# Moving two PSUM-to-SBUF copies per row tile from VectorE to ScalarE, and the output stores from GpSimd's queue to ScalarE's

### Which function is being tuned?

```python
xn = layernorm(x)                                  # x: 8 x 4096 x 2048, f32
a = tanh(xn @ Wa.T + ba); b = tanh(xn @ Wb.T + bb) # Wa, Wb: 64 x 2048
h[t] = a[t] * h[t-1] + b[t]                        # scan over the 4096 rows
attn = xn + h @ Wout.T + bout                      # Wout: 2048 x 64
scale = mean(|weight|)                             # weight: 2048 x 2048
w_t = clip(round(weight / scale), -1, 1)
ffn = xn @ (w_t * scale).T + bias
y = x + attn + ffn
```

### What does the change do?

VectorE's two copies of the transposed tile (`xnT` from `ptr`) become two ScalarE copies, which stand in ScalarE's program behind `hsbe`, the last of its work for a tile. The store of each finished output tile is issued by ScalarE ahead of the next tile's tanh, where it waits for both evictions; GpSimd keeps the statistics chains alone. The waits on `s_tr`, `s_ffn`, `s_ev` and `s_st` stay what they were, on other engines.

```diff
--- before.py
+++ after.py
@@ -258,6 +258,12 @@
             scalar.drain()
             scalar.copy(xnT[:, 1024:2048], ptr[:, 1024:2048]).then_inc(s_xnT, 1)
             for k in range(NT):
+                if k >= 1:
+                    scalar.wait_ge(s_ev, 2 * k)
+                    scalar.dma_start(
+                        out=y_d[128 * (k - 1):128 * k, :],
+                        in_=outb[:, ((k - 1) % 2) * D:((k - 1) % 2 + 1) * D]
+                    ).then_inc(s_st[(k - 1) % 2], 16)
                 scalar.wait_ge(s_ab, k + 1)
                 if k >= 1:
                     scalar.wait_ge(s_scan, k)
@@ -283,7 +289,27 @@
                 scalar.drain()
                 scalar.activation(hsbe[0:64, :], hs[:, :], AF.Identity,
                                   bias=0.0, scale=invs64[:, :]).then_inc(s_hsb, 1)
-
+                if k < NT - 1:
+                    j = k + 1
+                    jsl = j % 2
+                    scalar.wait_ge(s_tr, 2 * k + 3)
+                    if k >= 1:
+                        scalar.wait_ge(s_ffn, k)
+                    scalar.drain()
+                    scalar.copy(xnT[:, jsl * D:jsl * D + 1024],
+                                ptr[:, 0:1024]).then_inc(s_xnT, 1)
+                    scalar.wait_ge(s_tr, 2 * k + 4)
+                    scalar.drain()
+                    scalar.copy(xnT[:, jsl * D + 1024:jsl * D + 2048],
+                                ptr[:, 1024:2048]).then_inc(s_xnT, 1)
+
+            scalar.wait_ge(s_ev, 2 * NT)
+            scalar.dma_start(
+                out=y_d[128 * (NT - 1):128 * NT, :],
+                in_=outb[:, ((NT - 1) % 2) * D:((NT - 1) % 2 + 1) * D]
+            ).then_inc(s_st[(NT - 1) % 2], 16)
+            scalar.wait_ge(s_st0, 16 * ((NT + 1) // 2))
+            scalar.wait_ge(s_st1, 16 * (NT // 2))
 
         @block.vector
         def _(vector):
@@ -372,19 +398,6 @@
                 vector.tensor_copy(h_in[:, 0:1], hs[:, TT - 1:TT])
                 if k < NT - 2:
                     sums_sqs(k + 2)
-                if k < NT - 1:
-                    j = k + 1
-                    jsl = j % 2
-                    vector.wait_ge(s_tr, 2 * k + 3)
-                    if k >= 1:
-                        vector.wait_ge(s_ffn, k)
-                    vector.drain()
-                    vector.tensor_copy(xnT[:, jsl * D:jsl * D + 1024],
-                                       ptr[:, 0:1024]).then_inc(s_xnT, 1)
-                    vector.wait_ge(s_tr, 2 * k + 4)
-                    vector.drain()
-                    vector.tensor_copy(xnT[:, jsl * D + 1024:jsl * D + 2048],
-                                       ptr[:, 1024:2048]).then_inc(s_xnT, 1)
                 vector.wait_ge(s_mix, 2 * k + 1)
                 if k >= 2:
                     vector.wait_ge(s_st[ksl], 16 * (k // 2))
@@ -623,14 +636,8 @@
 
             chain(0)
             chain(1)
-            for k in range(NT):
-                if k < NT - 2:
-                    chain(k + 2)
-                ksl = k % 2
-                g.wait_ge(s_ev, 2 * k + 2)
-                g.dma_start(out=y_d[128 * k:128 * (k + 1), :],
-                            in_=outb[:, ksl * D:(ksl + 1) * D]
-                            ).then_inc(s_st[ksl], 16)
+            for k in range(2, NT):
+                chain(k)
             g.wait_ge(s_st0, 16 * ((NT + 1) // 2))
             g.wait_ge(s_st1, 16 * (NT // 2))
 
```

### What did one profiled run look like?

One profiled execution on the slowest core, in us unless ns is written; L12 is line 12 of the kernel. 1 busy time (PEld: TensorE's weight loads), 2 busy tenths in 40 slices (PEclk: granted clock), 3 DMA queues, 4 the chain that ended last, 5 costly groups with the idle time before them and its releaser, 6 DMA issues.

```text
span 752.2 us, 11310 instructions; the slowest of 8 cores (746.1 to 752.2 us)
## 1 busy us (share of the span) xinstructions
PE 592.6 (79%) x3804; PEld 312.7 (42%) x3804; DVE 391.7 (52%) x365; ACT 172.8 (23%) x188; POOL 214.9 (29%) x742
## 2 busy tenths in 40 slices
PE   0121244418999999999999999999999999999995
PEld 0111244404444444444444444444444444444442
DVE  0000299953465555565556655555575656666631
ACT  2285354523111111111111111211111111111110
POOL 1000022634033241413424333333333333333410
PEclk9999999999999999999999999999999999999998
DMA  8979368601322333333232324333333333333212
GB/s 231 327 254 335 114 228 279 221 1 57 113 113 112 113 112 112 113 112 113 113 112 113 112 113 132 132 144 137 129 113 112 113 113 112 113 112 114 112 73 95
DMA packets 17071, 103.02 MB, mean 137 GB/s; under 512 B 4566, under 2 KB 4598, under 8 KB 4598
## 3 DMA queue, kind: packets, MB, share of 16 engines
q1 hardware_dynamic: 9590, 51.96, 21.2%
q0 software_dynamic: 7424, 50.34, 17.8%
HBM read 68.73 MB, written 33.55 MB: 136 GB/s over the span
## 4 chain that ended last, share of the span: by engine, by line
PE 52%; DMA 15%; DVE 13%; DVEq 10%; issue 4%; ACT 2%; SPq 2%; POOLq 1%; ACTq 1%; POOL 0%
PE pffn L514 13%; PE pffn L517 12%; PE pffn L525 12%; PE pffn L529 12%; DMA sx<-x 6%; DVE outb L392 4%; DMA vv<-wf 4%; DVEq L391 2%; DMA sqscr<-wf 2%; DVE wbn L333 2%; DVE sums L345 2%; DVEq L385 2%; DMA wasb<-wb 2%; SPq L171 2%; PE ptr L539 2%
## 5 line engine op out<-in xcount | busy, mean ns | idle before, releaser
L514 PE MATMUL pffn<-w_rhs,xnT 128*128 128x512 bf16 x512 | 196.5, 384 | 23.2 <-DVE outb L392 23.2
L517 PE MATMUL pffn<-w_rhs,xnT 128*128 128x512 bf16 x512 | 196.4, 384 | 0.0
L525 PE MATMUL pffn<-w_rhs,xnT 128*128 128x512 bf16 x512 | 194.0, 379 | 0.0
L529 PE MATMUL pffn<-w_rhs,xnT 128*128 128x512 bf16 x512 | 194.0, 379 | 0.0
L345 DVE TENSOR_REDUCE sums<-sx 128x1 f32<-128x2048 f32 x32 | 73.1, 2286 | 154.1 <-DMA sx<-x 153.8
L275 ACT ACTIVATE xnb<-sx,nmr,yr 128x2048 bf16<-128x2048 f32 x31 | 64.9, 2094 | 125.8 <-POOLq L622 125.7
L514 PEld LDWEIGHTS pffn<-w_rhs,xnT 128*128 128x128 bf16 x512 | 50.5, 99 | 85.9 <-issue 30.5
L265 ACT ACTIVATE sa<-pab 64x128 f32<-64x128 f32 x32 | 8.7, 271 | 329.2 <-PE pab L502 329.2
L588 POOL TENSOR_SCALAR mm_<-sums 128x1 f32<-128x1 f32 x32 | 9.8, 306 | 256.7 <-DVE sqscr L347 248.5
L525 PEld LDWEIGHTS pffn<-w_rhs,xnT 128*128 128x128 bf16 x512 | 50.1, 98 | 60.4
L529 PEld LDWEIGHTS pffn<-w_rhs,xnT 128*128 128x128 bf16 x512 | 50.1, 98 | 60.4
(11 more groups left out here) (101 smaller groups left out, 598.1 us busy)
## 6 DMA issues: line engine op xcount, KB each, us to landing
sx<-x SPq DMA_DIRECT2D x32, 1024.0 KB, 5.5
y<-outb POOLq DMA_DIRECT2D x32, 1024.0 KB, 6.1
outb<-wf POOLq DMA_DIRECT2D x11, 1024.0 KB, 7.0
wtile<-wf SPq DMA_DIRECT2D x8, 1024.0 KB, 11.0
vv<-wf SPq DMA_DIRECT2D x8, 1024.0 KB, 10.2
sqscr<-wf POOLq DMA_DIRECT2D x5, 1024.0 KB, 7.4
wasb<-wa SPq DMA_DIRECT2D x1, 512.0 KB
wosb<-wout SPq DMA_DIRECT2D x16, 32.0 KB, 9.9
```

The costliest lines, as they stand in the source:

```text
L514: tensor.matmul(pffn[:, 0:512], lhs, w_rhs[:, 2048 * c:2048 * c + 512], start=st_, stop=False)
L517: tensor.matmul(pffn[:, 512:1024], lhs, w_rhs[:, 2048 * c + 512:2048 * c + 1024], start=st_, stop=False)
L525: tensor.matmul(pffn[:, 1024:1536], lhs, w_rhs[:, 2048 * c + 1024:2048 * c + 1536], start=st_, stop=False)
L529: ins = tensor.matmul(pffn[:, 1536:2048], lhs, w_rhs[:, 2048 * c + 1536:2048 * c + 2048], start=st_, stop=False)
```

### How long did it take before?

| quantity | before |
|---|---|
| time, median of 3 runs (lowest to highest) | 753.6 us (752.96 to 755.64) |
| time of the profiled execution | 753.74 us |
| its span (slowest core, core 6) | 752.2 us |
| TensorE matmul busy | 592.6 us, 79% |
| VectorE busy | 391.7 us, 52% |
| ScalarE busy | 172.8 us, 23% |
| GpSimd busy | 214.9 us, 29% |
| mean granted TensorE clock, core 6 | 0.992 |

### What happened to the run time?

Change in run time: -1.8%.

| quantity | before | after |
|---|---|---|
| median of 10 runs | 755.35 us | 741.04 us |
| ratio of the undisturbed runs | | 0.9815 (95% interval 0.9795 to 0.9835) |
| profiled execution's span, slowest core | 752.2 us (core 6) | 739.7 us (core 6) |
| first evictions of a tile, median interval | 17.63 us | 17.30 us |
| first to last tile's first eviction, median of 8 cores (largest) | 546.4 us (551.8 us) | 535.4 us (536.8 us) |

By the ratio the change made the kernel 1.85% faster, 14.0 us of 755.35 us. Forecast was 747.5 us against the 753.6 us known then, a gain of 6.1 us, less than half of that. Medians are over all runs; executions in which the cores of a die ran at a lower clock and took some per cent longer (up to 791.29 us before) are left out of every ratio.

The account below looks back on a forecast made before the run. TensorE was taken to bound the second stage, waiting only at tile boundaries; 31 boundaries at 0.18 us give 5.6 us, the last store about 0.5 us, so 753.6 us falls to 747.5 us, range 744.0 to 752.5.

Parts of the forecast that it names:

- TensorE at the tile boundary sets the time, and waits there for the eviction behind the copies: Second stage: TensorE waits only at the tile boundary, 0.74 us, until VectorE's first eviction ends behind two 0.69 us copies.
- the eviction would leave the path and ScalarE's pair of copies would be the last gate: Tile boundary: eviction ends near 446.4, off the path; ScalarE's two 1.01 us copies come last, ending near 446.25.
- the last eight chunks of the small product need 0.55 us: Small product before the big matmuls: its other eight chunks, after ScalarE's second copy, take half of 1.07 us.
- a boundary gains 0.1 to 0.25 us, counted as 0.18 us: Tile boundary: big matmuls start near 447.0 instead of 447.22; 31 boundaries at 0.18 us give 5.6 us.
- most of TensorE's 0.74 us wait at a boundary would be handed to slower copies: Tile boundary: most of the 0.74 us wait goes to ScalarE's 1.01 us copies and is not gained.
- every boundary costs the same: Tile boundaries of the second stage: all 31 counted at one gain of 0.18 us each.
- the last store would be issued 0.5 us sooner: Kernel end: last store, issued 0.56 us behind the last eviction, goes sooner from idle ScalarE, for about 0.5 us.
- ScalarE's wait for the evictions ahead of tanh costs nothing: ScalarE's program in each tile: the wait stands ahead of tanh, whose result is needed much later in the tile.
- ScalarE's copies might be stretched by VectorE's reading PSUM at the same time: Tile boundary: copies stretched to 1.27 us, big matmuls 0.25 us later, near 761 us; slower by over 0.5% given 0.08.

### Why was the prediction wrong?

The main cause of the measured outcome is that VectorE no longer does two copies ahead of the eviction for which TensorE waits at each of 31 tile boundaries. Its first eviction of a tile now starts 1.71 us behind the first transposes instead of 2.40 us, TensorE starts the next tile's big matmuls 0.34 us earlier, and the tile takes 17.30 us instead of 17.63 us. The changed kernel took 741.04 us. With the copies alone moved the kernel took 740.63 us (ratio 0.9808), with the stores alone moved 754.26 us (ratio 1.0004). With the changed kernel and two idle copies put back on VectorE ahead of the eviction it took 753.92 us (ratio 0.9978).

- **That TensorE at the tile boundary sets the time, and waits there for the eviction behind the copies: right.** The idle copies moved the eviction's start to 2.29 us, 0.11 us short of before, and the interval to 17.53 us, 0.10 us short of before.
- **That the eviction would leave the path and ScalarE's pair of copies would be the last gate: right.** The second copy was forecast to end 2.86 us behind the first transposes and ended at 2.90 us; TensorE followed 0.15 us later, as forecast. Giving one of the two copies back to VectorE took the interval to 16.95 us and the kernel to 734.75 us.
- **That the last eight chunks of the small product need 0.55 us, half of the 1.07 us of sixteen: this term was too large.** They took 0.44 us (458.25 to 458.69). The 1.07 us holds the end of the last matmul, for which the next matmul on the engine does not wait. The rate stood in the same timeline of before: eight transposes of the same 128 columns, begun at 443.39, were followed 0.45 us later by the next eight.

```profile
443.84 0.61 PE L544 MATMUL ptr<-sidn,xnb 128*128 128x128 bf16 x8
```

- **That a boundary gains 0.1 to 0.25 us, counted as 0.18 us: this is the step that failed.** The prediction's own terms, second copy's end at 446.25, 0.15 us and 0.55 us, add up to 446.95, which is 0.27 us earlier than the 447.22 of before. This was rounded to 447.0, 0.22 us earlier, and then shaded down to 0.18 us without a reason given. With 0.44 us in place of 0.55 us the same sum gives 446.84, 0.38 us earlier, and 0.34 us were measured. So 31 boundaries were put at 5.6 us, and at 0.34 us they give 10.5 us. Measured on the median core were 11.0 us from first to last eviction (546.4 to 535.4 us) and 0.7 us in the first boundary ahead of these. The 1.2 us above 10.5 us lie in intervals of before that were longer than the median one, on core 0 two of 18.05 and 18.08 us.
- **That most of TensorE's 0.74 us wait at a boundary would be handed to slower copies: right, but less of it than forecast.** The copy takes 1.01 us on ScalarE and took 0.69 us on VectorE, and 0.34 us of the 0.74 us were gained. The Trainium skill says in "VectorE: DVE Perf Modes", section "Why PSUM operands drop a tier", that an operand in PSUM caps VectorE at its twofold rate, and at the single rate for f32. The trace agrees, for two different operations: 1024 columns took 0.69 us in the bf16 copy and 1.28 us in the f32 eviction. So the copies left the engine that does them faster, and the change paid only because that engine had the eviction to do next.
- **That every boundary costs the same: this was left out of the sum, and it did not make the gain.** On core 6, the slowest of before, first to last eviction took 551.8 us, 5.4 us more than on the median core. A late load of x held the sums, the sums held the copies, TensorE waited 0.84 and 0.77 us in one boundary, and the granted clock fell to 0.50 for some three and a half microseconds; the interval that began there was 19.32 us long. The Trainium skill, "TensorE: Matmul & The Clock Gate", section "What's actually happening", says that the clock is set by how busy the engine has been recently. The trace agrees in so far as two waits stood ahead of the fall, but waits of 0.91 and about 0.77 us in one boundary of another core were followed by no fall. In the one profile of each kernel, with the copies alone moved no interval on any core was over 17.37 us, with the stores moved as well two were late, and with idle or real copies back on VectorE 12 and 8 were, up to 19.22 us.
- **Whether these late boundaries made the rest of the gain: the runs do not put it there.** Over the undisturbed runs with a span on record for every core (23 of before, 11 of the changed kernel) the slowest core's span fell from 752.8 to 739.7 us in the median, 13.1 us, and the median span of all cores from 748.6 to 735.6 us, 13.0 us. So the core in the middle gained as much as the slowest. The profiles account for 12.7 us of it on the median core: 11.0 us between the first and the last eviction, 0.7 us in the first boundary, whose eviction also stood behind two copies (on core 6 it began 2.34 us behind the next tile's transposes, then 1.65 us), and 1.0 us at the end of the span.
- **That the last store would be issued 0.5 us sooner: right, but a second gain beside it was left out.** The store was issued 0.56 us behind the last eviction's end before (747.21 against 746.65) and 0.08 us behind it after (735.55 against 735.47). From the issue to the end of the span it took 4.99 us from GpSimd's queue and 4.15 us from ScalarE's; over all 32 stores the median from issue to landing fell from 6.1 to 4.2 us. On record is that both changed together, the queue and the time of the store in a tile, so which of them shortened it is open. On this core the two together are 1.3 us, 1.0 us in the median of the cores. The times do not resolve so little: with the stores alone moved the time was the same within 0.3% either way.

```profile
745.37 1.28 DVE L398 SCALAR_TENSOR_TENSOR outb<-pffn,negs,vv 128x1024 f32<-128x1024 f32 x1
```

```profile
734.19 1.28 DVE L411 SCALAR_TENSOR_TENSOR outb<-pffn,negs,vv 128x1024 f32<-128x1024 f32 x1
735.55 0.34 ACTq L307 DMA_DIRECT2D y<-outb  x1
```

- **That ScalarE's wait for the evictions ahead of tanh costs nothing: right.** With the stores alone moved, which brings this wait alone, the median interval stayed at 17.63 us.
- **That ScalarE's copies might be stretched by VectorE's reading PSUM at the same time: it did not happen.** The copies took 1.01 us with an eviction beside them, as without one.

### What carries over to other kernels?

When one engine's last steps release the engine that sets the time, count where each of its instructions must end and not how long it is: a copy that is 0.32 us slower elsewhere can still be worth moving. Take the time that a run of matmuls holds its engine from start to start of what follows, not from a group's span, which holds the last one's latency. And fixed work that stands in a program behind a wait for a load can inherit a late load; look at all cores and at the longest intervals, and then at the spans of all runs before you put a gain down to them.

### What did the runs show of the hardware?

On core 6 of before, two short waits in one boundary, 0.84 us and 0.77 us with the small product between them, were followed by a granted clock of 0.50 for some three and a half microseconds, and by matmuls 0.43 us apart. The same came behind waits of 0.47 and 0.77 us on that core. With two idle copies in the changed kernel it came on core 7 behind waits of 0.32 and 0.83 us. In the kernel before it did not come on core 6 behind waits of 0.55 and 0.77 us, nor on core 2 behind waits of 0.91 and about 0.77 us. On core 2 the second wait is shown as 0.98 us, because the first of the big matmuls, 0.215 us ahead of this one, is missing from the record:

```profile
350.60 0.21 PE L497 MATMUL pab<-sonr,babr 1*128 1x128 bf16 x1 [0.91 <-DVE xnT L382]
350.75 1.25 PE L502 MATMUL pab<-xnT,wab 128*128 128x128 bf16 x16
352.98 0.38 PE L517 MATMUL pffn<-w_rhs,xnT 128*128 128x512 bf16 x1 [0.98 <-DVE outb L392]
```

The clock behind it, and the clock of core 6 behind its waits of 0.47 and 0.77 us, in the last column but two:

```profile
353.00:354.00 1.00, 1.00 (x5) 0.46 (x5) 0.99 (x1) 0.00 (x0) 0.56 (x3) 1.00 0.00 0
```

```profile
304.00:305.00 1.00, 1.00 (x3) 0.30 (x2) 0.90 (x2) 0.00 (x0) 0.70 (x3) 0.50 0.03 8
```

So waits of this size can be followed by the fall and need not be; what decides it is not shown. Where a boundary had only the usual wait of 0.74 us, the interval stayed at 17.63 us, and the cores with few or no late boundaries had a mean clock of 0.996 to 0.998. That a late boundary can cost this second time, about 1.7 us (19.32 against 17.63 us), was not expected.
